# First stage of a pre-norm attention and feed-forward layer in another order: first loads, gene weight halves, sums and values

### What does this kernel compute?

```python
def _genetic_fitness(g):                       # g: heads x T x 64
    dot = jnp.einsum('bhid,bhjd->bhij', g, g)
    nrm = jnp.linalg.norm(g, axis=-1)
    corr = dot / (nrm[..., :, None] * nrm[..., None, :] + 1e-08)
    m = _mask(t)[None, None]                   # j <= i and j >= i - 128
    corr = (corr * m + 1.0) / 2.0
    gene_means = jnp.mean(corr, axis=3)
    denom = gene_means + 0.5
    sum_inv = jnp.sum(1.0 / denom, axis=2, keepdims=True)
    gene_fitness = 1.0 / (denom * sum_inv)
    weighted = corr * gene_fitness[..., None]
    masked = weighted * m + (1.0 - m) * NEG
    return jax.nn.softmax(masked, axis=-1)

def attn(x):
    g = x @ Wg.T + bg;  v = x @ Wv.T + bv      # both split into heads
    return merge(_genetic_fitness(g) @ v) @ Wo.T + bo

def ffn(x):
    h = jnp.square(jax.nn.relu(x @ W_fc.T))
    y = h @ W_proj.T
    # five steps: mem = 0.9 mem + y - (mem > 1), count mem > 1; mean of the counts
    ...

x = x + attn(layernorm(x))
x = x + ffn(layernorm(x))
```

### What does the change do?

The order of the first stage is changed. SyncE asks for the second input tile only when the first half of the gene weights has landed, and for the third tile and the constants when the second half has. TensorE multiplies tiles 0 and 1 by the first half, then both by the second. VectorE sums the squares ahead of the products, ScalarE makes the inverse norm ahead of the inverse, and GpSimd's product of a tile waits for the scaling of the next one. The values follow four tiles later instead of three (with seven turned tiles kept instead of five), and at the stage's end they use two pairs of banks and are spread between the last window product, the sum of the inverses and the first scores. The output weights are loaded later, and the output bias goes to another buffer.

```diff
-LV = 3
+NX = 7
+LV = 4
@@ tiles and banks
+    VB = [0, 4]
+    def gene_bank(t, nh):
+        return 1 if (t, nh) == (1, 0) else 2 + nh
+    def gene_count(t, nh):
+        return {(0, 0): 1, (1, 0): 2, (0, 1): 3}.get((t, nh), 2 * t + nh + 1)
+    def value_bank(v):
+        return VB[v % 2] if v >= NT - 4 else 4
@@ sync_program
+        sp.wait_ge(s_wg[0], 16)
         sp.dma_start(out=xa[1][:], in_=xin[128:256, :]).then_inc(s_x[1], 16)
+        sp.wait_ge(s_wg[1], 16)
+        sp.wait_ge(s_xn, 1)
+        sp.dma_start(out=xa[0][:], in_=xin[256:384, :]).then_inc(s_x[0], 16)
         for dst, src in CST:
             sp.dma_start(out=dst[:], in_=src[:]).then_inc(s_cst, 16)
-        for t in range(NT + 2):
+        for t in range(1, NT + 2):
...
-            if t == 6:
-                sp.dma_start(out=cvec[:], in_=bass.AP(bgo, D, [[0, 128], [1, D]])
-                             ).then_inc(s_bo, 16)
...
+        sp.wait_ge(s_gh, NT)
+        sp.wait_ge(s_ssq, NT)
+        sp.dma_start(out=x2[1][:], in_=bass.AP(bgo, D, [[0, 128], [1, D]])).then_inc(s_bo, 16)
@@ gpsimd_program
-        gp.dma_start(out=wo_sb[:].rearrange("p (c d) -> p c d", c=NC),
-                     in_=woT[:].rearrange("(c p) d -> p c d", p=128)).then_inc(s_wo, 16)
         for t in range(NT):
+            if t == 5:
+                gp.dma_start(out=wo_sb[:].rearrange("p (c d) -> p c d", c=NC),
+                             in_=woT[:].rearrange("(c p) d -> p c d", p=128)).then_inc(s_wo, 16)
             gp.wait_ge(s_inv, t + 1)
-            gp.wait_ge(s_gh, t + 1)
+            gp.wait_ge(s_gh, min(t + 2, NT))
@@ tensor_program (genes, window and values are the loops of before as functions)
-        for t in range(NT + LV - 1):
...
+        genes(0, 0)
+        turn_x(1)
+        genes(1, 0)
+        genes(0, 1)
+        genes(1, 1)
+        window(0)
+        turn_x(2)
+        for t in range(2, NT):
+            genes(t, 0)
+            genes(t, 1)
+            if t + 1 < NT:
+                turn_x(t + 1)
+            window(t - 1)
+            if t >= LV:
+                values(t - LV)
+        values(NT - 4)
+        window(NT - 1)
+        values(NT - 3)
+        values(NT - 2, (0,))
+        te.wait_ge(s_inv, NT)
+        te.matmul(ps[:, 512 * 6:512 * 6 + 256], onesf_sb[:], inv_sb[:],
+                  start=True, stop=True).then_inc(s_is, 1)
+        values(NT - 2, (1,))
+        values(NT - 1, (0,))
...
         score(0)
         score(1)
-        values(NT - 1)
+        values(NT - 1, (1,))
@@ vector_program
-        ve.wait_ge(s_cst, N_CST)
-        ve.tensor_scalar(bandm[:], band_sb[:, 0:256], 1.0 / (2 * T), None, ALU.mult
-                         ).then_inc(s_bs, 1)
         ve.wait_ge(s_bb, 1)
         for t in range(NT + 1):
...
                     ve.tensor_tensor(prod[:, 512 * nh:512 * nh + 512], bank(6 + nh),
                                      ghat[q % 3][:, 512 * nh:512 * nh + 512], ALU.mult
                                      ).then_inc(s_pw, 1)
+            if t < NT:
+                ve.wait_ge(s_sq, t + 1)
+                ve.tensor_reduce(ssq[:, 16 * (t % 2):16 * (t % 2) + 16], heads(gsq[:]), AX, ALU.add
+                                 ).then_inc(s_ssq, 1)
+            if t >= 1:
                 ve.wait_ge(s_pw, 2 * q + 2)
...
                 ve.tensor_reduce(gene[:, 16 * (q % 2):16 * (q % 2) + 16], heads(prod[:]), AX, ALU.add
                                  ).then_inc(s_ge, 1)
             if t < NT:
-                ve.wait_ge(s_sq, t + 1)
-                ve.tensor_reduce(ssq[:, 16 * (t % 2):16 * (t % 2) + 16], heads(gsq[:]), AX, ALU.add
-                                 ).then_inc(s_ssq, 1)
                 ve.wait_ge(s_rq, t + 1)
...
+            if t == 0:
+                ve.wait_ge(s_cst, N_CST)
+                ve.tensor_scalar(bandm[:], band_sb[:, 0:256], 1.0 / (2 * T), None, ALU.mult
+                                 ).then_inc(s_bs, 1)
+                stats(2)
+                shift(2)
@@ scalar_program, per tile t (unit: Ln and Exp of the norms; inverse: Ln and Exp of the genes)
+            unit(t)
+            if t == 0:
+                rstd_of(2, s_mv, s_lv, s_rs)
+                normed(2)
+            else:
+                inverse(t - 1)
             if t >= LV:
                 out_v(t - LV)
+        out_v(NT - 4)
+        inverse(NT - 1)
+        out_v(NT - 3)
+        out_v(NT - 2)
```

More of the change, by code:

```diff
@@ L109, in build_core @@
     cvec = at("cvec", o + 6 * KB, 1024, F32)
+    xnT = [at(f"xnT{i}", o + 6 * KB + 2 * KB * (i - 5), 1024, BF16) for i in range(5, 7)]
     cvh = at("cvh", o, 1024, BF16)
@@ L130, in build_core @@
     w += 4 * KB
-    xnT = [at(f"xnT{i}", w + 2 * KB * i, 1024, BF16) for i in range(5)]
+    xnT = [at(f"xnT{i}", w + 2 * KB * i, 1024, BF16) for i in range(5)] + xnT
     w += 10 * KB
@@ L441, in turn_x, with values @@
             turn(psT[0], xn[t % 2]).then_inc(s_trx, 1)
[L443 to L448, removed]
+        def values(v, halves=(0, 1)):
+            b0 = value_bank(v)
+            for nh in halves:
+                if nh == 0:
+                    if v >= NT - 3:
+                        te.wait_ge(s_vev, v - 1)
+                    elif v > 0:
+                        te.wait_ge(s_vev, v)
+                    else:
+                        te.wait_ge(s_bb, 1)
@@ L449, in values @@
                 if v == 0:
                     te.wait_ge(s_wv[nh], 16)
+                if v == NT - 4 and nh == 0:
+                    te.wait_ge(s_xT, NT)
                 for k in range(NC):
-                    mm = te.matmul(bank(4 + nh), xnT[v % 5][:, 128 * k:128 * k + 128],
+                    mm = te.matmul(bank(b0 + nh), xnT[v % NX][:, 128 * k:128 * k + 128],
                                    wv_sb[:, 1024 * k + 512 * nh:1024 * k + 512 * nh + 512],
                                    start=(k == 0), stop=(k == NC - 1))
-            mm.then_inc(s_V, 1)
+                if nh == 1:
+                    mm.then_inc(s_V, 1)
@@ new lines, in genes @@
+        def genes(t, nh):
+            if nh == 0:
+                te.wait_ge(s_xT, t + 1)
+            if t == 0:
+                te.wait_ge(s_wg[nh], 16)
+            elif t > 1 or nh == 1:
+                te.wait_ge(s_g, 2 * t - 1 + nh if t > 1 else 2)
+            for k in range(NC):
+                mm = te.matmul(bank(gene_bank(t, nh)), xnT[t % NX][:, 128 * k:128 * k + 128],
+                               wg_sb[:, 1024 * k + 512 * nh:1024 * k + 512 * nh + 512],
+                               start=(k == 0), stop=(k == NC - 1))
+            mm.then_inc(s_G, 1)
@@ new lines, in window @@
+        def window(q):
+            te.wait_ge(s_gh, q + 1)
+            if q == 0:
+                te.wait_ge(s_bs, 1)
+            for nh in range(2):
+                if q > 0:
+                    te.wait_ge(s_pw, 2 * q - 1 + nh)
+                    te.matmul(bank(6 + nh), bandm[:, 0:128],
+                              ghat[(q - 1) % 3][:, 512 * nh:512 * nh + 512],
+                              start=True, stop=False)
+                te.matmul(bank(6 + nh), bandm[:, 128:256],
+                          ghat[q % 3][:, 512 * nh:512 * nh + 512],
+                          start=(q == 0), stop=True).then_inc(s_W, 1)
@@ L464, in tensor_program @@
         mm.then_inc(s_bm, 1)
-        for t in range(NT + LV - 1):
[L466 to L494, removed]
-                values(t - LV)
[L496 to L499, removed]
@@ L501, in constant_row @@
+        values(NT - 2, (1,))
+        values(NT - 1, (0,))
         def constant_row(nh):
             if nh == 0:
+                te.wait_ge(s_vev, NT - 1)
                 te.wait_ge(s_bvr, 1)
@@ L689, in vector_program @@
         shift(1)
-        ve.wait_ge(s_cst, N_CST)
-        ve.tensor_scalar(bandm[:], band_sb[:, 0:256], 1.0 / (2 * T), None, ALU.mult
-                         ).then_inc(s_bs, 1)
         ve.wait_ge(s_bb, 1)
         for t in range(NT + 1):
[L695 to L699, removed]
+            if t > 0 and t + 2 < NT:
                 stats(t + 2)
@@ L702, in vector_program @@
                 for nh in range(2):
-                    ve.wait_ge(s_G, 2 * t + nh + 1)
+                    ve.wait_ge(s_G, gene_count(t, nh))
                     if t >= 2:
                         ve.wait_ge(s_sq, t - 1)
-                    ve.tensor_tensor(g_sb[t % 2][:, 512 * nh:512 * nh + 512], bank(2 + nh),
+                    ve.tensor_tensor(g_sb[t % 2][:, 512 * nh:512 * nh + 512],
+                                     bank(gene_bank(t, nh)),
                                      bgB[:, 512 * nh:512 * nh + 512], ALU.add).then_inc(s_g, 1)
-            if t + 2 < NT:
+            if t > 0 and t + 2 < NT:
                 shift(t + 2)
@@ L732, in vector_program @@
                                  by_head(rq, 16 * (t % 2), 32), ALU.mult).then_inc(s_gh, 1)
+            if t == 0:
[4 more added lines that the diff above has]
+                shift(2)
+            if t == NT:
```

(53 more changed lines are left out.)

### What did one profiled run look like?

The page is one execution under the profiler, slowest core; times in us unless marked ns, Lnnn a source line. Parts: engine busy times, 40 slices in busy tenths (PEclk is TensorE's granted clock), DMA queues, the critical chain, the costliest instruction groups (busy, mean ns, idle before and its releaser), DMA issues.

```text
span 809.6 us, 12734 instructions; the slowest of 8 cores (806.0 to 809.6 us)
## 1 busy us (share of the span) xinstructions
PE 729.6 (90%) x4292; PEld 344.3 (43%) x4292; DVE 476.3 (59%) x730; ACT 278.6 (34%) x466; POOL 43.7 (5%) x37
## 2 busy tenths in 40 slices
PE   2677989887899589998999999999999999999996
PEld 1233444433455255544444444444444444444442
DVE  1478888872698488855325664335654256633357
ACT  3235555533787487733310023300033100233000
POOL 1112122121000000000000000000000000000000
PEclk9789999998999799999999999999999999999998
DMA  9899456331979865999941230023210012300031
GB/s 169 126 191 223 105 113 121 55 78 33 175 172 164 210 126 194 168 229 209 191 127 53 65 91 2 1 66 90 67 40 0 2 52 74 83 0 1 14 91 52
DMA packets 62657, 81.46 MB, mean 101 GB/s; under 512 B 36609, under 2 KB 40833, under 8 KB 61570
## 3 DMA queue, kind: packets, MB, share of 16 engines
q1 hardware_dynamic: 52082, 57.58, 26.6%
q0 software_dynamic: 10512, 23.07, 19.7%
HBM read 75.39 MB, written 19.92 MB: 118 GB/s over the span
## 4 chain that ended last, share of the span: by engine, by line
PE 65%; DVE 11%; issue 9%; DMA 6%; ACT 5%; SPq 2%; DVEq 1%; ACTq 0%; POOL 0%; POOLq 0%
PE ps L585 27%; PE ps L609 26%; PE ps L634 3%; DMA wg_sb<-wgT 3%; ACT e L945 3%; DMA x2d<-x 3%; PE ps L452 2%; DVE ssq L724 2%; DVE prod L714 2%; PE ps L474 2%; DVE st L674 1%; DVE cnt L846 1%; PE ps L553 1%; PE psT L433 1%; SPq L315 1%
## 5 line engine op out<-in xcount | busy, mean ns | idle before, releaser
L951 ACT ACTIVATE frb<-ps 128x512 f32<-128x512 f32 x128 | 76.6, 598 | 312.8 <-PE ps L585 298.1
L771 DVE TENSOR_TENSOR hA<-frb 128x512 bf16<-128x512 f32 x96 | 64.8, 691 | 78.0 <-ACT frb L951 78.0
L846 DVE SCALAR_TENSOR_TENSOR cnt<-ps,cnt 128x512 bf16<-128x512 f32 x128 | 88.6, 692 | 15.8 <-DVE cnt L841 5.4
L609 PE MATMUL ps<-wpB,hA 128*128 128x512 bf16 x384 | 85.7, 379 | 0.0
L474 PE MATMUL ps<-wg_sb,xnT 128*128 128x512 bf16 x256 | 65.0, 412 | 14.4 <-DMA wg_sb<-wgT 9.3
L841 DVE TENSOR_SCALAR cnt<-ps 128x512 bf16<-128x512 f32 x32 | 22.0, 688 | 93.8 <-PE ps L609 93.8
L585 PE MATMUL ps<-xT2b,wfcB 128*128 128x512 bf16 x256 | 65.7, 379 | 0.0
L585 PE MATMUL ps<-xT2b,wfcA 128*128 128x512 bf16 x256 | 65.7, 379 | 0.0
L585 PE MATMUL ps<-xT2a,wfcB 128*128 128x512 bf16 x256 | 65.7, 379 | 0.0
L585 PE MATMUL ps<-xT2a,wfcA 128*128 128x512 bf16 x256 | 65.7, 379 | 0.0
L945 ACT ACTIVATE e<-ps 128x1024 bf16<-128x1024 f32 (+1 forms) x64 | 60.3, 995 | 9.5 <-PE ps L535 9.4
(11 more groups left out here) (97 smaller groups left out, 944.5 us busy)
## 6 DMA issues: line engine op xcount, KB each, us to landing
xa<-xin SPq DMA_DIRECT2D x16, 512.0 KB, 4.0
xr<-xin SPq DMA_DIRECT2D x16, 512.0 KB, 6.6
x2d<-x SPq DMA_DIRECT2D x16, 512.0 KB, 8.8
x2r<-x2d SPq DMA_DIRECT2D x16, 512.0 KB, 4.2
out<-ob SPq DMA_DIRECT2D x32, 256.0 KB, 2.0
wfcA<-wfcT POOLq DMA_DIRECT2D x4, 1024.0 KB, 23.2
wfcB<-wfcT POOLq DMA_DIRECT2D x4, 1024.0 KB, 17.2
xtd<-xt SPq DMA_DIRECT2D x12, 256.0 KB, 8.8
```

The costliest lines, as they stand in the source:

```text
L609: mm = te.matmul(bank(y0 + nh), hid(f)[:, 128 * tti:128 * tti + 128], wproj(f, nh), start=(f == 0), stop=(f == NF - 1))
L771: ve.tensor_tensor(hid(f), frb[F % 3][:], frb[F % 3][:], ALU.mult).then_inc(s_h, 1)
L846: op = ve.scalar_tensor_tensor(cnt[(n + k) % 2][:], y, TH[k], cnt[(n + k - 1) % 2][:], ALU.is_gt, ALU.add)
L951: sc.activation(frb[F % 3][:], bank(FB[F % 4]), AF.Relu).then_inc(s_r, 1)
```

### How fast was the old version?

| what | value |
|---|---|
| time, median of 3 runs | 809.93 us (809.88 to 811.19) |
| profiled execution: its own time | 810.84 us |
| profiled execution: span of its slowest core | 809.6 us |
| spans of the 8 cores | 806.0 to 809.6 us |
| TensorE matmul busy | 729.6 us (90%) |
| VectorE busy | 476.3 us (59%) |
| ScalarE busy | 278.6 us (34%) |
| GpSimd busy | 43.7 us (5%) |
| TensorE clock granted, mean of the cores | 0.972 to 0.982 of full |

### What was predicted before the run?

The prediction took VectorE to set the first stage's pace, with TensorE the limit after the change. It summed 809.9 - 11.8 (loop) - 8.4 (end) + 2 (start) = 791.7 us, range 785 to 800.

### Did it help?

Run time went down by 1.8%.

The changed kernel takes 795.80 us (median of 4 runs, 795.10 to 796.14); the kernel before took 809.93 us in the runs beside it (median of 3, 809.88 to 811.19). The ratio is 0.982 with a 95% interval of 0.980 to 0.984: faster by 14.1 us. The forecast was 791.7 us, with a range of 785 to 800.

The account below looks back on a forecast made before the run.

Parts of the forecast that it names:

- With the idle time hidden and GpSimd's product out of the way VectorE would need 7.77 us a tile, and TensorE becomes the limit: First-stage loop: VectorE falls from 9.28 to 7.77 us a tile, below TensorE's 8.44, so TensorE sets the pace.
- The scaling takes 1.81 us beside GpSimd's product; making GpSimd wait for the scaling should give back the 0.58 us: First-stage loop, VectorE: scaling falls from 1.81 to 1.23 us once GpSimd's product waits for the next tile's scaling.
- A tile saves 0.84 us, 11.8 in all: First-stage loop: from 9.28 us a tile to TensorE's 8.44, over the 14 tiles behind the first two.
- The end saves 8.4 us: End of first stage: last window product to first weighing falls from 22.7 to 14.3 us.
- one value tile moves into the idle time before the last window product: End of first stage, TensorE: one value tile goes ahead into the 3.30 us idle before the last window product.
- the count was 14.3 us: End of first stage: 0.9, 10.4 for three value tiles, 0.6, about 1 for scores, 1.4 for the last eviction.
- The start loses 2 us: Start: constants and third input tile are asked for after both gene weight halves; pairing tiles wins part back; 2 us lost.
- the constants come late: Start, slower case: constants asked for at about 28 us hold VectorE some 11 us; 812.5 us total, chance of slower 0.05.
- shift as a whole: Stages behind the first: unchanged, they and their transfers only move earlier, with no gain or loss of their own.

### Why the prediction came near, and which of its steps failed

The kernel before took 809.9 us and the changed one 795.8; the forecast was 791.7, with a range of 785 to 800. The time lies in the range, 4.1 us over the forecast. It was summed up from three terms: the first stage's loop saves 11.8 us, the stage's end saves 8.4, the start loses 2. All three were off, the last by a factor of four; the loop's error has the other sign than those of the end and the start, and that the sum came so near is in part luck.

**Main cause.** The order of the sums. VectorE had set the pace of the first stage at 9.28 us a tile, with 0.93 us of idle time before each scaling. With the squares summed first, the 1.2 us sum of the products runs while ScalarE makes the inverse norm. This alone, put on the kernel before, gave 794.1 us, 16.0 us less; the whole change gave 14.1 less. All the rest of the change together added nothing: the new start cost 8.5 us (with the start put back the kernel took 787.3), and the rest won 6.8 (787.3 against 794.1 with the order alone). Of that rest the new end of the stage is the part that was tried, 5.9 us with the end alone put back; the later load of the output weights was not tried by itself.

**"With the idle time hidden and GpSimd's product out of the way VectorE would need 7.77 us a tile, and TensorE becomes the limit": right.** Scalings are 7.54 us apart where VectorE alone sets the pace, and TensorE then works without a gap.

**"The scaling takes 1.81 us beside GpSimd's product; making GpSimd wait for the scaling should give back the 0.58 us": the size was right, the cause was not.** The scaling did fall from 1.81 to 1.22 us. But with GpSimd's wait undone in the changed kernel it stayed at 1.22 us (794.6 us), and it was 1.22 us too with the order alone. The new order does it: before, GpSimd's product began at 92.55 us and the scaling 1.17 us behind it; with the inverse norm made first, the inverse comes last, and the product begins 0.96 us after the scaling. The trace of before already had this. The prediction read its scaling of 1.23 us at 65.77 us as one without GpSimd's product beside it, but a product began 0.49 us behind it, and there the product was the longer one, 2.50 us:

```profile
66.26 2.50 POOL L403 TENSOR_TENSOR gh<-ghat,inv_sb 128x1024 bf16<-128x1024 bf16 x1 [11.74 <-DMA R<-gh]
...
92.55 1.90 POOL L403 TENSOR_TENSOR gh<-ghat,inv_sb 128x1024 bf16<-128x1024 bf16 x1 [7.38 <-ACT inv_sb L926]
```

GpSimd's wait helps only under the old order of the sums: the loop takes 8.69 us a tile with both (the changed kernel with the order put back) and 9.28 us with the old order and no wait (the kernel before). The SBUF page of the Trainium skill ("SBUF — State Buffer", section "SBUF: two separate sides") says that VectorE and GpSimd take a shared port pair as an exclusive lock for a whole instruction, a VectorE operation with two SBUF inputs among them where GpSimd's reads SBUF, and that the one that comes second is blocked. The trace agrees on who pays: whichever of the two started second was the longer one, the scaling by 0.59 us before (1.81 for 1.22), GpSimd's product by 0.60 us at 66.26 (2.50 for 1.90) and by 0.11 with the order alone (2.01 for 1.90). Each is 0.14 or 0.15 us less than the time for which the two ran side by side (0.73, 0.74 and 0.26 us).

**"A tile saves 0.84 us, 11.8 in all": mis-sized.** TensorE's floor was taken from its busy share (18.20 of 20.00 us, 8.44 us of a tile of 9.28). It measured 8.22, so that a tile saves 1.06 us, 14.8 over 14 tiles; from the second scaling to the last 15.4 us were saved. In the trace of before TensorE stands idle 0.90 us a tile, which leaves 8.38 and not 8.44, as the 20 us are no whole number of tiles. The other 0.16 us are the tail of the last product ahead of the idle time (0.38 us long, where products start 0.22 us apart), which costs nothing once the next product follows at once. The start-to-start time of equal work gives the floor.

**"The end saves 8.4 us": the step that failed is that one value tile moves into the idle time before the last window product and costs nothing there.** From the last scaling to the first weighing 24.8 us became 20.7: 4.1 saved. The moved tile waited 2.02 us for an eviction from banks that it does not use, and then TensorE ran in part at the lower clock, 5.30 us for 3.62. With that wait taken away the stretch took 16.8 us and the kernel 792.65 us, 3.2 less. The rest of the end did what it was counted for: from the last window product to the first weighing the count was 14.3 us, and 22.7 became 13.6. With the end put back the kernel took 801.7 us, 5.9 more.

**"The start loses 2 us": the worst term.** It cost 8.5. The prediction saw the constants come late, but they were no trouble: VectorE took them up at 38.48 us without a wait. What it missed is the order of TensorE's program. The second input tile was asked for at 14.59 us, when the first weight half had landed, and came at 21.50; normalised and turned it was ready for its product at 27.81. The second weight half had landed by 22.12, but its first product stood behind that tile's product by the first half, so it could not use the 5.9 us by which the weights came sooner. The third tile's statistics, behind the first scaling now (38.62 instead of 21.88), then put its product at 46.22 us, against 39.81 with the start put back. At the fourth scaled tile the lag is 7.3 us (65.21 against 57.96), most of what the time shows. Which of these three (the late load, the paired halves, the late statistics) costs how much was not tried.

**Later stages "shift as a whole": nearly.** Between the first weighing and the end of the span 2.2 us came back (612.2 for 610.0). In the 20 us behind the first weighing the profiled core's granted TensorE clock was 0.83, before 0.91, and from 342.9 to 362.9 us it was 0.91, before in the same part of the work 1.00. This is read from the traces only; no run singled it out. With the start put back the same stretch took 610.2 us, though the clock behind its first weighing was 0.83 too, so the cause stays open.

### What carries over to other kernels?

Where two engines pass small results back and forth, put the work that the other engine waits for first and independent work behind it: the exchange of two sums was worth as much as the whole rewriting. When loads are set in a row so that weights land sooner, look at what stands first in the program of the engine that uses them: a product that needs the delayed load stands in front of those that don't. And measure parts of a change one at a time; one that costs 8.5 us can hide in a gain of 14.

### What did the runs show of the hardware?

A short idle time of TensorE can cost more than itself. After 2.02 us without work a value tile of 16 matrix products of 512 columns took 5.30 us instead of 3.62, its first part at the lower clock (1.2 GHz, a product every 0.43 us) and the rest at 2.4 GHz (0.22 us); after 3.12 us of waiting with a few small products a tile took 6.08. The removal of the 2.02 us wait brought 3.2 us. But the length of the wait does not decide it alone: in the changed kernel with the order of the sums put back, the same tile waited 2.08 us at the same place and then ran at the full clock (1.00 from 171 to 175 us), 3.61 us. What differed is not shown.

```profile
171.30 3.61 PE L479 MATMUL ps<-wv_sb,xnT 128*128 128x512 bf16 x16 [2.08 <-ACT R L943]
```

The page "TensorE: Matmul & The Clock Gate" of the Trainium skill, section "What's actually happening", says that the clock is throttled by default and released by activity. The trace agrees: after the wait the granted clock was 0.50, and it came back to 1.00 while products ran.

The cores of one chip did not keep together. After, the spans lie between 787.2 and 795.1 us. The slowest core and the fastest began the third tile's gene product at almost the same time (46.22 and 46.13 us), but it took 6.57 us in one and 5.04 in the other, and the scaling behind it began at 57.67 and 56.04. The granted clock from 40 to 60 us was 0.69 and 0.77. By the first weighing they were 2.7 us apart (182.92 and 180.25), so that the other 5.2 us arose behind it, where the granted clock of the first 20 us was 0.83 and 1.00. Windows view of the slowest and of the fastest core, from 40 to 60 us:

```profile
40.00:60.00 20.00, 13.82 (x64) 6.15 (x64) 16.58 (x26) 10.26 (x21) 2.87 (x2) 0.69 0.52 127
```

```profile
40.00:60.00 20.00, 12.44 (x64) 5.77 (x64) 18.01 (x30) 11.31 (x24) 3.79 (x2) 0.77 0.68 141
```
